# The causal mask as one matmul of full height per head and bank

### What is the reference?

```python
S = jnp.einsum('hid,hjd->hij', K, Q) * SCALE
idx = jnp.arange(T)
delta = idx[:, None] - idx[None, :]
decay = jnp.where(delta < 0, 0.0, -delta.astype(jnp.float32) ** ALPHA)
S = jnp.where(delta < 0, -jnp.inf, S) + decay
C = jax.nn.softmax(S, axis=-1)
attn = jnp.einsum('hij,hjd->hid', C, V)
```

### What does the change do?

Each head's mask is one matmul over all 128 rows, with the identity that the kernel already holds in bfloat16 and one triangle of 128 x 128, in place of two matmuls over 64 rows each. The split identity and its load are gone, and the counts of the waits on the constants fall from 12 to 11 loads.

```diff
                 if last:
-                    for z in range(2):
-                        for par in range(2):
-                            at = slice(64 * par, 64 * par + 64)
-                            mm = pe.matmul(bank(b + par)[:, w - P:w], eye2[at, z, :], neg_m[at, z, :], start=False, stop=(z == 1))
+                    for par in range(2):
+                        mm = pe.matmul(bank(b + par)[:, w - P:w], identb[:, :], neg_m[:, :], start=False, stop=True)
...
                 if diag:
-                    for z in range(2):
-                        for par in range(2):
-                            at = slice(64 * par, 64 * par + 64)
-                            mm = pe.matmul(bank((e + par) % 3)[:, off:off + P], eye2[at, z, :], neg_e[at, z, :],
-                                           start=False, stop=(z == 1))
-                            if z == 1:
-                                mm.then_inc(s_e, 1)
+                    for par in range(2):
+                        pe.matmul(bank((e + par) % 3)[:, off:off + P], identb[:, :], neg_e[:, :], start=False, stop=True).then_inc(s_e, 1)
...
-    def halves(m):
-        m = m.reshape(2, P // 2, P).transpose(1, 0, 2)
-        return np.concatenate([m, m]).astype(bf)
...
-        "eye2": halves(np.eye(P)), "neg_m": halves(lower), "neg_e": halves(lower.T),
+        "neg_m": lower.astype(bf), "neg_e": lower.T.astype(bf),
```

More of the change, by code:

```diff
@@ L418, in adaln_two_layers @@
         identb = sb("identb", [P, P], BF16)
-        eye2 = sb("eye2", [P, 2, P], BF16)
-        neg_m = sb("neg_m", [P, 2, P], BF16)
-        neg_e = sb("neg_e", [P, 2, P], BF16)
+        neg_m = sb("neg_m", [P, P], BF16)
+        neg_e = sb("neg_e", [P, P], BF16)
         gab = sb("gab", [P, NLAY, 2 * D])
@@ L759, in _ @@
             load_wmod(1)
-            for dst, name in ((identh, "identh"), (identb, "identb"), (gate_s, "gate_s"), (up_s, "up_s")):
+            for dst, name in ((identh, "identh"), (identb, "identb"), (gate_s, "gate_s"), (up_s, "up_s"),
+                              (neg_m, "neg_m"), (neg_e, "neg_e")):
                 sp.dma_start(dst[:, :], a[name]).then_inc(s_const, 16)
-            for dst, name in ((eye2, "eye2"), (neg_m, "neg_m"), (neg_e, "neg_e"), (pre, "pre")):
-                sp.dma_start(dst[:, :, :], a[name]).then_inc(s_const, 16)
+            sp.dma_start(pre[:, :, :], a["pre"]).then_inc(s_const, 16)
             sp.dma_start(down_s[:, :], a["down_s"].partition_broadcast(P)).then_inc(s_const, 16)
@@ L858, in split_ffn @@
                 else:
-                    pool.wait_ge(s_const, 16 * 12)
+                    pool.wait_ge(s_const, 16 * 11)
                     link(nc.gpsimd.tensor_copy(gate_w16[:, 0, :, :], gate_w[:, :, :]))
@@ L1263, in _ @@
                     if it[1:3] == (0, 0) and it[3:] == (0, 0, 0):
-                        pe.wait_ge(s_const, 16 * 12)
+                        pe.wait_ge(s_const, 16 * 11)
                     max_pair(it)
```

### What did one profiled run look like?

One profiled execution on the slowest core, in us unless ns is written; L12 is line 12 of the kernel. 1 busy time (PEld: TensorE's weight loads), 2 busy tenths in 40 slices (PEclk: granted clock), 3 DMA queues, 4 the chain that ended last, 5 costly groups with the idle time before them and its releaser, 6 DMA issues.

```text
span 1612.9 us, 35060 instructions
## 1 busy us (share of the span) xinstructions
PE 1434.2 (89%) x13272; PEld 601.3 (37%) x13272; DVE 1202.2 (75%) x1592; ACT 1036.0 (64%) x2043; POOL 306.4 (19%) x367
## 2 busy tenths in 40 slices
PE   7977888899899997976799989999999989998998
PEld 4632333333333353442133332333233333245664
DVE  5578698888785043787899988998899889716675
ACT  2235566777688832321499979997899879963442
POOL 1201032000000031223501604000400040036143
PEclk9978899999999999996699999999899999999999
DMA  7611121111000002224002000000000000012463
GB/s 227 138 29 40 48 65 30 33 30 45 5 2 2 1 14 67 47 46 135 1 7 51 7 6 7 7 6 7 6 7 7 7 2 2 9 53 83 142 180 103
DMA packets 57610, 68.53 MB, mean 42 GB/s; under 512 B 10563, under 2 KB 53123, under 8 KB 56707
## 3 DMA queue, kind: packets, MB, share of 16 engines
q1 hardware_dynamic: 54379, 57.90, 13.1%
q0 software_dynamic: 3072, 8.39, 1.7%
HBM read 45.29 MB, written 26.74 MB: 45 GB/s over the span
## 4 chain that ended last, share of the span: by engine, by line
PE 35%; DVE 14%; issue 7%; ACT 4%; POOL 2%; DMA 2%; SPq 0%; POOLq 0%; DVEq 0%; ACTq 0%
PE psum L1120 11%; DVE mpart L1592 11%; PE psum L1095 7%; PE psum L1064 5%; PE psum L1184 2%; PE psum L1229 2%; ACT probs L1347 2%; PE psum L1248 1%; PE psum L1170 1%; POOL sorted_x L905 1%; DMA key_region<-sorted_y,idx 1%; PE psum L1028 1%; PE psum L1161 1%; PE psum L1220 1%; POOL hT L923 1%
## 5 line engine op out<-in xcount | busy, mean ns | idle before, releaser
L1592 DVE TENSOR_REDUCE mpart<-psum 128x2 f32<-128x1024 f32 (+2 forms) x832 | 916.0, 1158 | 119.3 <-PE psum L1064 96.2
L1347 ACT ACTIVATE probs<-psum 128x512 f32<-128x512 f32 (+3 forms) x1664 | 845.0, 573 | 184.3 <-PE psum L1095 106.0
L1120 PE MATMUL psum<-probs,v_region 128*17 128x256 f32 (+2 forms) x6144 | 499.0, 397 | 12.2 <-ACT out_sb L1362 8.4
L1064 PE MATMUL psum<-key_region,row_region 50*128 50x512 f16 (+3 forms) x1664 | 324.3, 385 | 84.9 <-DVE mpart L1592 65.3
L1095 PE MATMUL psum<-row_region,key_region 52*128 52x512 f16 (+3 forms) x1664 | 354.3, 381 | 17.6 <-ACT probs L1347 15.4
L1095 PEld LDWEIGHTS psum<-row_region,key_region 52*128 52x128 f16 x1664 | 98.2, 93 | 373.0 <-ACT probs L1347 300.8
L1120 PEld LDWEIGHTS psum<-probs,v_region 128*17 128x17 f32 x6144 | 102.9, 95 | 208.3 <-issue 110.5
L1064 PEld LDWEIGHTS psum<-key_region,row_region 50*128 50x128 f16 x1664 | 94.7, 94 | 182.6 <-DVE mpart L1592 120.0
L827 POOL TENSOR_SCALAR vare<-mv 128x4 f32<-128x4 f32 x16 | 3.7, 230 | 584.3 <-DVE mv L1513 581.6
L1382 ACT ACTIVATE probs<-psum,gate_s 128x512 f32<-128x512 f32 (+1 forms) x24 | 16.5, 687 | 75.9 <-PE psum L1161 75.9
L930 POOL TENSOR_TENSOR key_region<-probs,key_region 128x512 f16<-128x512 f32 (+1 forms) x24 | 27.9, 1163 | 184.0 <-ACT key_region L1391 183.9
(11 more groups left out here) (175 smaller groups left out, 1356.6 us busy)
## 6 DMA issues: line engine op xcount, KB each, us to landing
parts<-key_region SPq DMA_DIRECT2D x32, 256.0 KB, 2.5
key_region<-parts SPq DMA_DIRECT2D x48, 128.0 KB, 4.2
row_region<-parts SPq DMA_DIRECT2D x192, 32.0 KB
sorted_x<-in_zero SPq DMA_DIRECT2D x46, 128.0 KB, 2.6
key_region<-sorted_x SPq DMA_DIRECT2D x46, 128.0 KB, 2.1
sorted_y<-key_region SPq DMA_DIRECT2D x46, 128.0 KB
key_region<-in_wmod SPq DMA_DIRECT2D x2, 1536.0 KB, 12.0
x_sb<-in_x SPq DMA_DIRECT2D x4, 512.0 KB, 8.3
```

The costliest lines, as they stand in the source:

```text
L1064: mm = pe.matmul(bank(b + par)[:, 0:w], rows[at, g, hp, r * P:(r + 1) * P], keys[at, g * HP + hp, q * CH:q * CH + w], start=True, stop=not ...
L1120: mm = pe.matmul(psum[32 * h:32 * h + VW, SUM_BANK, lo:hi], v_sb[:, jt, g * HG + h, :], probs[:, (S0[y] + s) % 2, h, lo:hi], start=(jt == ...
L1347: nc.scalar.activation(probs[:, (S0[y] + s) % 2, 2 * hp + par, off:CH], psum[:, e % 3, off:CH], ACT.Exp, scale=SCALES[y]).then_inc(s_p, 1)
L1592: V.tensor_reduce(mpart[:, n % NG, at:at + 2, q:q + 1], psum[:, b:b + 2, 0:w], AX.X, ALU.max).then_inc(drained(*item)[0], 1)
```

### How fast was the old version?

| | us |
|---|---|
| median of 3 runs | 1619.27 (1619.17 to 1622.26) |
| profiled execution | 1615.01 |
| its span | 1612.9 |
| PE busy | 1434.2 (89%) |
| DVE busy | 1202.2 (75%) |
| ACT busy | 1036.0 (64%) |

### What happened to the run time?

Run time went up by 1.7%.

| | before | after |
|---|---|---|
| median, us | 1621.18 (10 runs) | 1648.84 (10 runs) |
| range, us | 1618.08 to 1626.79 | 1641.74 to 1657.82 |
| ratio | | 1.0166, 95% interval 1.0143 to 1.0190 |
| profiled execution, us | 1615.01 | 1653.32 |
| its span, us | 1612.9 | 1651.2 |

What follows compares the result with a forecast made beforehand. TensorE was taken to set the pace in layer 0's attention, VectorE and ScalarE close behind. 145 groups x 0.22 = 32 us more on TensorE, about 60% reaching the end: +19 us, 1638 us, range 1615 to 1662.

Steps and rivals of the forecast that it cites:

- No time for columns is saved: Layer 0's attention masks: 512 of 1,024 matmuls go, but half-height pairs already run side by side, about two passes of 128 columns.
- A mask between two half-height pieces pays 0.22 us more: Mask between scores and maxima in layer 0's attention: pays both shape changes, 0.10 before full height and 0.12 on return.
- The estimate of 145 such groups: About 100 of 128 score groups and 45 of 128 maximum groups stand before half-height work: 145 x 0.22 = 32 us.
- A mask ahead of the values pays what was paid before: Mask groups directly ahead of the values in layer 0's attention: no added cost on TensorE from full height.
- 60% of it reaches the end: Of 32 us more on TensorE, about 60% lengthens the kernel, +19 us, as VectorE and ScalarE already make it wait.
- Later stages keep their time: Stages after layer 0's attention, where all causal masks lie (roughly 75 to 553 us), were claimed unchanged.
- The way to a faster end: Gap belongs to float32 values, not height; halving mask instructions saves 0.03 us per group, ending at 1612 us; faster 0.14.

### Why was the prediction right, and where its steps were off?

The change replaces four matmuls over 64 rows by two over 128 in each of 256 groups of causal masks, all in layer 0's attention. The forecast was 1638 us, 19 us slower; measured were 1648.84, 27 us slower (ratio 1.0166, 1.0143 to 1.0190).

**The main cause, shown.** TensorE pauses about 0.10 us each time its work changes between shapes of the array. The masks of half height followed scores and maximum blocks of half height without a pause; those of full height pay one pause on entry in all 256 groups, and one more behind them where half-height work follows. One matmul of a single column over 128 rows, added to each group beside the untouched masks, made the kernel 45 us slower (37 to 54); the same column over 64 rows made it 6 us slower (2 to 10). The trace shows what TensorE does in the pause: where the shape stays, the weights of a mask are loaded a median of 0.10 us ahead of its matmul, under the work before it; where it changes, the load starts with the matmul, in all 256 groups, and lasts 0.09 to 0.12 us. The Trainium skill, "TensorEngine Tiling (Array Packing)", section "Key Properties", says that changing the tiling mode, and not just the tile, drains TensorE; the trace agrees, at about 0.10 us for one change.

**No time for columns is saved: held.** The prediction said that pairs of half-height masks run side by side, so that four take as long as two of full height. In the trace four of them held PE for 0.11 us ahead of half-height work, and two of full height 0.12 us ahead of a transpose, where neither has a pause.

**A mask between two half-height pieces pays 0.22 us more: held.** It measured 0.20: 0.10 ahead of the mask (512 columns of scores hold PE 0.32 us in place of 0.22) and 0.10 behind it (0.22 us until the maximum blocks in place of 0.12). The estimate of 145 such groups was close too; the timeline shows 122 with no wait behind them and some 20 with one.

**A mask ahead of the values pays what was paid before: this step failed.** The pause ahead of the values was taken to move from behind the mask to ahead of it, as if both were the same full height. Such a mask still takes 0.22 us until the values start, and the entry costs 0.10 us besides (after the 36 masks of scores somewhat less, as their 0.27 us until the values fell to 0.22). The values load 17 weight columns and the mask 128, and that is a change of shape as well. The Trainium skill, "TensorEngine Tiling (Array Packing)", section "Available Configurations", lists 128x128 and 128x32 as two modes. That the pause isn't due to the values' float32 shows ahead of a float32 transpose with 128 weight columns: 0.12 us and no pause. With these 105 groups the sum is 142 x 0.20 + 105 x 0.10 = 39 us of TensorE, where the prediction had 32. It is an upper estimate, since some 20 of the 142 groups stand before a wait that can hide the pause behind them. The stage shows 40.4 us more busy time, and the lower clock is part of that: from its clock in the two executions (0.94 and 0.92) 24 us more at the lower level, worth about 5 us by the line below.

**60% of it reaches the end: too low.** In the profiled pair the stage became 29 us longer for 40 us more of TensorE, 73%; by the medians, 27 of 40, it is 68%. The other 11 us filled idle time in which TensorE waited for VectorE and ScalarE. By the masks' kind the share differs. With full height for the scores' masks alone the kernel was 18 us slower (8 to 28), and the stage 20 us longer for 21 more of TensorE; with it for the maxima's alone the kernel was 7 us slower (3 to 10), and the stage 5 us longer for 11. A score's mask stands ahead of an exponential that ScalarE is waiting for: ScalarE waits 53 us for masks in this stage before, 74 after, 75 with full height for the scores' masks alone and 57 with it for the maxima's alone.

**The clock was left out.** It was granted at 0.92 of full speed in the stage, where it was 0.94. A straight line through the spans and clocks of 61 executions, with an offset for each kernel, gives 0.21 us for each us at the lower level (0.16 to 0.26); the 32 us more at that level over the whole kernel are then worth about 7 of the 27 us, an estimate. That the lower clock follows from the pauses is likely, since a single column per group brought the mean clock of the executions from 0.952 to 0.942 over 128 rows and left it at 0.951 over 64, but why it does stays open. So the 27 us hold an unproven part of about 7 beside the pauses themselves.

**Later stages keep their time: held.** From the start of the last mask to the end it is 1059.6 us before and 1062.8 after.

**The way to a faster end** was that the pause belongs to the float32 values, so that fewer instructions would save about 8 us. The float32 transpose without a pause and the single column rule it out.

**The account as a whole.** The direction and the mechanism of the forecast held. Three of its terms were too low or missing (the groups ahead of the values, the share that reaches the end, the clock), all to the same side, and together they make the step from 19 to the measured 27 us; what each gave isn't separated.

### What carries over to other kernels?

Count TensorE's changes of shape (64 or 128 rows, 128 weight columns or a narrow tile) in the order in which the work is issued, before counting matmuls: here each costs 0.10 us, about as much as 240 columns at full clock (from 256 to 512 columns of scores the distance to the mask grows by 0.11 us), and one matmul of full height between two of half height costs that twice. A small matmul that sits between packed half-height ones should have their shape, even if it takes twice the instructions. To find such a pause, compare the starts of neighbouring groups on the timeline, and the start of each weight load with that of its matmul; a mean length doesn't show it.

### What did the runs show of the hardware?

- The pause doesn't depend on the columns: a matmul of one column over 128 rows between half-height ones made the following one start 0.21 us later in all (0.10 ahead, 0.11 behind), while one over 64 rows made it start at the same time as itself.
- Where the shape changes, the weight load isn't done ahead: the first load of a mask group leads its matmul by at most 0.01 us in all 256 groups after, by a median of 0.10 before. Full height alone doesn't prevent it, as the load of the transpose behind a full-height mask leads again (358.31 against 358.36).
- PE's busy time counts the pauses as busy, since a matmul's modelled end covers them: 40.4 us more (some of it due to the lower clock) with 520 recorded matmuls fewer in the stage.
- Two kernels that differ only in the rows of a one-column matmul were granted 0.90 and 0.94 of full clock in the same stage of their profiled executions (0.942 and 0.951 over all of each, in the mean of 6 and 10), the lower one with PE busier: 484 of 532 us against 421 of 482. The row of that stage in the kernel with the column over 128 rows:

```profile
77.00:609.00 532.00, 484.00 (x4954) 180.00 (x4956) 360.06 (x439) 329.34 (x686) 36.66 (x47) 0.90 0.11 28
```

and with the column over 64 rows:

```profile
80.00:562.00 482.00, 421.06 (x4950) 165.22 (x4948) 358.22 (x438) 328.28 (x686) 36.68 (x47) 0.94 0.11 30
```
